# A graph attention kernel: the projection spread in pairs over eight flips with four x buffers, and the final stage's moments and ratios in PSUM

**Profile.** How to read it: one execution, slowest core, us unless ns; L and a number is a source line. 1 busy time by engine, 2 the same in 40 slices (tenths; PEclk the granted TensorE clock), 3 DMA queues, 4 the chain that set the end, 5 groups by cost and what they waited for, 6 DMA issues and landing times.

```text
span 4790.3 us, 89585 instructions
## 1 busy us (share of the span) xinstructions
PE 2971.6 (62%) x17447; PEld 2651.1 (55%) x17448; DVE 3580.3 (75%) x8750; ACT 2916.8 (61%) x8562; POOL 3356.8 (70%) x3388
## 2 busy tenths in 40 slices
PE   1276666666666666666666666666666666666640
PEld 1245555556656566556566666666566666656640
DVE  9977888888888888887666666666666666666678
ACT  8757777777555555555555555555555555555545
POOL 0006777777777777777777777777777777777766
PEclk7588889888888878888888888888888888887875
DMA  1043333333333333333333333333333333333323
GB/s 37 16 124 100 101 101 101 102 101 101 102 101 102 100 99 100 102 100 100 101 105 105 105 105 105 105 105 105 105 105 105 105 105 105 105 104 105 105 85 90
DMA packets 213197, 473.44 MB, mean 99 GB/s; under 512 B 55546, under 2 KB 106230, under 8 KB 212982
## 3 DMA queue, kind: packets, MB, share of 16 engines
q0 software_dynamic: 159360, 435.37, 31.5%
q1 hardware_dynamic: 53622, 35.58, 2.5%
HBM read 451.49 MB, written 19.25 MB: 98 GB/s over the span
## 4 chain that ended last, share of the span: by engine, by line
DVE 26%; DMA 24%; POOL 20%; issue 17%; PE 5%; DVEq 4%; ACT 4%; POOLq 1%; SPq 0%; ACTq 0%
DMA kv<-kv_rows,ring_idx 23%; POOL kv L489 20%; DVE prod L1060 7%; DVE att L1064 7%; DVE acc L1084 3%; DVEq L333 2%; DVE keys L894 2%; DVE wgt L1076 2%; DVE keys L895 2%; DVEq L340 1%; PE psum L805 1%; DVE att L1069 1%; ACT keys L677 1%; PE psum L793 1%; ACT ring_loc L605 1%
## 5 line engine op out<-in xcount | busy, mean ns | idle before, releaser
L489 POOL DMA_INDIRECT kv<-kv_rows,ring_idx x3320 | 3244.5, 977 | 1165.8 <-issue 841.7
L783 PE MATMUL psum<-ident,onehot 128*128 128x128 f32 x3320 | 645.2, 326 | 1213.8 <-ACT onehot L620 1211.5
L1084 DVE TENSOR_TENSOR acc<-acc,psum 128x136 f32 x3320 | 981.3, 296 | 513.3 <-issue 266.0
L805 PE MATMUL psum<-wgt,onehot 128*128 128x136 f32 x6640 | 1239.5, 344 | 173.6 <-DVE acc L1084 154.0
L805 PEld LDWEIGHTS psum<-wgt,onehot 128*128 128x128 f32 x6640 | 1114.2, 245 | 236.8 <-DVE acc L1084 155.9
L793 PE MATMUL psum<-q_nodes,onehotT 128*128 x6640 | 1147.1, 328 | 57.9 <-ACT onehotT L633 36.0
L783 PEld LDWEIGHTS psum<-ident,onehot 128*128 128x128 f32 x3320 | 423.4, 162 | 1368.3 <-ACT onehot L620 1358.3
L793 PEld LDWEIGHTS psum<-q_nodes,onehotT 128*128 128x128 f32 x6640 | 1047.7, 239 | 106.6 <-issue 94.1
L614 ACT ACTIVATE distance<-iota,ring_loc 128x128 bf16<-128x128 bf16 x3320 | 1054.3, 388 | 2.7 <-DVE keys L1048 2.6
L1060 DVE TENSOR_TENSOR prod<-kv,psum 128x512 f32<-128x512 f32 x830 | 569.7, 686 | 543.9 <-DMA kv<-kv_rows,ring_idx 498.4
L633 ACT ACTIVATE onehotT<-psum 128x512 f32<-128x512 f32 x830 | 493.4, 594 | 628.2 <-PE psum L783 625.4
(11 more groups left out here) (110 smaller groups left out, 1190.4 us busy)
## 6 DMA issues: line engine op xcount, KB each, us to landing
kv<-kv_rows,ring_idx POOLq DMA_INDIRECT x3320
kv_rows<-wgt SPq DMA_DIRECT2D x98, 128.0 KB, 1.7
kv<-in_x SPq DMA_DIRECT2D x26, 448.0 KB, 4.5
out<-keys SPq DMA_DIRECT2D x13, 448.0 KB, 3.2
src_later<-in_src SPq DMA_DIRECT2D x1, 859.0 KB, 8.3
keys<-in_dst SPq DMA_DIRECT2D x1, 859.0 KB, 7.9
kv<-in_x SPq DMA_DIRECT2D x2, 384.0 KB, 3.6
acc<-in_src SPq DMA_DIRECT2D x1, 703.5 KB, 4.4
```

Of the source, the lines that this page charges most:

```text
L489: pool.indirect_dma_start(kv[:, j, t, :], None, kv_dram, bass.IndirectOffsetOnAxis(ap=ring_idx[:, j, t:t + 1], axis=0)).then_inc(gathered[ ...
L783: ins = pe.transpose(T_BANK[:, t * P:(t + 1) * P], onehot[:, j % 4, t * P:(t + 1) * P], ident[:, :])
L805: ins = pe.matmul(seg(q, j, t), onehot[:, j % 4, t * P:(t + 1) * P], wgt[:, j % 2, t, :], start=True, stop=True)
L1084: dve.tensor_tensor(a, a, seg(q, j, t), ALU.add).then_inc(acc_done, 1)
```

**Old kernel.**

| what | before |
| --- | --- |
| time, median of three runs | 4798.28 us |
| the profiled execution's own time | 4792.04 us |
| its span | 4790.3 us |
| VectorE busy | 3580.3 us (75%) |
| GpSimd busy | 3356.8 us (70%) |
| TensorE busy | 2971.6 us (62%) |
| ScalarE busy | 2916.8 us (61%) |
| VectorE busy from 300 to 350 us, and from 4700 to 4750 us | 32.49 us, 47.47 us |
| GpSimd busy from 4700 to 4750 us | 34.88 us |
| TensorE's granted clock from 150 to 200, 200 to 250, 250 to 300 us | 0.50, 0.64, 0.87 |

**Reference program.**

```python
q = (embeds[rows] @ qTrans).reshape(e, 8, 16)
k = (embeds[cols] @ kTrans).reshape(e, 8, 16)
v = (embeds[cols] @ vTrans).reshape(e, 8, 16)
att = clip(einsum('ehd,ehd->eh', q, k), -10, 10)
expAtt = exp(att)
attNorm = segment_sum(expAtt, rows)[rows]
att = expAtt / (attNorm + 1e-8)
res = segment_sum((att[:, :, None] * v).reshape(e, 128), rows) + embeds
out = (res - mean(res)) * rsqrt(var(res) + 1e-6) * ln_scale + ln_bias
x = layernorm(x + out)          # eps 1e-5
```

**Change tried.** The projection is cut into portions of 5, 7, 5, 8, 5, 9, 5 and 5 pairs of blocks behind flips 13 to 20, instead of seven pairs behind each of flips 14 to 20. x has four buffers instead of two, each with a semaphore, and a load is issued behind the store of the seventh block in that buffer; TensorE waits for a buffer at its first block. The edges of the second part are loaded ahead of x. In the final stage the means and variances, the reciprocals of the sums' weights and the ratios are kept in PSUM instead of SBUF.

```diff
         junk = (acc[:, COLS[0]:COLS[0] + (COLS[0] + 1) // 2].bitcast(bf16)[:, 0:COLS[0]], junk_later[:, :])
-        xs = kv[:, :, :, :].rearrange("p a b c -> p (a b c)")[:, 0:2 * XC * D].rearrange("p (s b d) -> p s b d", s=2, b=XC)
+        xs = kv[:, :, :, :].rearrange("p a b c -> p (a b c)")[:, 0:4 * XC * D].rearrange("p (s b d) -> p s b d", s=4, b=XC)
         kv_out_buf = wgt[:, :, :, :].rearrange("p a b c -> p (a b c)")[:, 0:4 * KV].rearrange("p (s c) -> p s c", s=4)
...
         w_in, tail_in = sem("w_loaded"), sem("x_tail_loaded")
-        x_in = [sem("x_loaded_0"), sem("x_loaded_1")]
+        x_in = [sem(f"x_loaded_{n}") for n in range(4)]
         settled_p, settled_v = sem("settled_pool"), sem("settled_dve")
...
         COUNTS_AFTER = {1: 7, 2: 2, 3: 7, 4: 3, 5: 7, 6: 4, 7: 7, 8: 5, 9: 7, 10: 5, 11: 7, 12: 6}
-        PROJECT_AT = range(14, 21)
+        PROJECT_AFTER = {13: 5, 14: 7, 15: 5, 16: 8, 17: 5, 18: 9, 19: 5, 20: 5}
+        assert sum(PROJECT_AFTER.values()) == NB // 2
         assert FIRST_COUNTS + sum(COUNTS_AFTER.values()) >= NB - 1
...
+        def moments(u, o):
+
+            return bank(u)[:, 2 * XC * (o // 16):2 * XC * (o // 16 + 1)].rearrange("p (b s) -> p b s", b=XC)
+
+        recip_psum = bank(4)[:, 0:XC * H].rearrange("p (b h) -> p b h", b=XC)
+        ratio_psum = psum[:, 5 * CH:5 * CH + XC * D].rearrange("p (b d) -> p b d", b=XC)
+
         scale_bc = prod[:, 0:D]
...
-            load_x(0, XC, xs, 0, x_in[0])
-            load_x(1, XC, xs, 1, x_in[1])
             load_edges(PARTS[1])
+            for c in range(4):
+                load_x(c, XC, xs, c, x_in[c])
...
                 sp.dma_start(kv_dram[b * P:(b + 1) * P, :], kv_out_buf[:, b % 4, :]).then_inc(kv_out[b % 4], 16)
-                c = b // XC + 2
+                c = b // XC + 4
                 if b % XC == XC - 1 and c < NCH:
-                    sp.wait_ge(xt_psum, b + 1)
-                    load_x(c, XC if c < NCH - 1 else XC - 1, xs, c % 2, x_in[c % 2])
+                    load_x(c, XC if c < NCH - 1 else XC - 1, xs, c % 4, x_in[c % 4])
...
-            def project(g):
-                b0 = g * 2 * XC
-                take_xT(b0)
-                for u in range(XC):
-                    if u < XC - 1:
-                        take_xT(b0 + 2 * u + 2)
-                    take_qkv(b0 + 2 * u)
-
-            t = 1
+            def project(first, pairs):
+                take_xT(2 * first)
+                for u in range(first, first + pairs):
+                    if u + 1 < first + pairs:
+                        take_xT(2 * u + 2)
+                    take_qkv(2 * u)
+
+            t, pair = 1, 0
             for _ in range(FIRST_COUNTS):
...
                     t += 1
-                if n in PROJECT_AT:
-                    project(n - PROJECT_AT[0])
+                if n in PROJECT_AFTER:
+                    project(pair, PROJECT_AFTER[n])
+                    pair += PROJECT_AFTER[n]
             assert t == NB
...
                 act.wait_ge(chain, n)
-                act.activation(stat(u)[:, :, o + 2], stat(u)[:, :, o + 1], ACT.Sqrt, bias=eps[:, small:small + 1]).then_inc(std, 1)
+                act.activation(stat(u)[:, :, o + 2], moments(u, o)[:, :, 1], ACT.Sqrt, bias=eps[:, small:small + 1]).then_inc(std, 1)
...
                         pe.wait_ge(xt_sb, b - 1)
-                    x_b = x_tail[:, :] if b == NB - 1 else kv_flat[:, b % (2 * XC) * D:(b % (2 * XC) + 1) * D]
+                    if b % XC == 0:
+                        pe.wait_ge(x_in[b // XC % 4], 16 * (b // XC // 4 + 1))
+                    x_b = x_tail[:, :] if b == NB - 1 else xs[:, b // XC % 4, b % XC, :]
                     pe.transpose(bank(b % 2)[:, 0:P], x_b, ident[:, :]).then_inc(xt_psum, 1)
...
-            def project(g):
-                pe.wait_ge(x_in[0], 16 * g + 16)
-                pe.wait_ge(x_in[1], 16 * g + 16)
-                b0 = g * 2 * XC
-                turn_x(b0)
-                for u in range(XC):
-                    if u < XC - 1:
-                        turn_x(b0 + 2 * u + 2)
-                    multiply(b0 + 2 * u)
+            def project(first, pairs):
+                turn_x(2 * first)
+                for u in range(first, first + pairs):
+                    if u + 1 < first + pairs:
+                        turn_x(2 * u + 2)
+                    multiply(2 * u)
...
+            pair = 0
             for n in range(len(FLIP_AT)):
...
                         sentinels(PARTS[0], pos)
-                if n in PROJECT_AT:
-                    if n == PROJECT_AT[0]:
+                if n in PROJECT_AFTER:
+                    if pair == 0:
                         pe.wait_ge(w_in, 48)
                         pe.wait_ge(tail_in, 16)
-                    project(n - PROJECT_AT[0])
+                    project(pair, PROJECT_AFTER[n])
+                    pair += PROJECT_AFTER[n]
...
                 for b in range(XC):
-                    ins = dve.bn_aggr(stat(u)[:, b, o:o + 2], stat(u)[:, b, o - 6:o])
+                    ins = dve.bn_aggr(moments(u, o)[:, b, :], stat(u)[:, b, o - 6:o])
                 ins.then_inc(chain, 1)
...
                 dve.wait_ge(inv, c + 1)
-                dve.scalar_tensor_tensor(stat(u)[:, :, o + 4], stat(u)[:, :, o], -1.0, stat(u)[:, :, o + 3],
+                dve.scalar_tensor_tensor(stat(u)[:, :, o + 4], moments(u, o)[:, :, 0], -1.0, stat(u)[:, :, o + 3],
                                          ALU.mult, ALU.mult).then_inc(coef, 1)
...
                     sums = acc[:, bass.ds(c * (XC * WD), XC * WD)].rearrange("p (b w) -> p b w", b=XC)
-                    recip = stat(u)[:, :, 12:12 + H]
                     unit = ones[:, 0:XC * H].rearrange("p (b h) -> p b h", b=XC)
-                    dve.scalar_tensor_tensor(recip, sums[:, :, D:WD], 1e-8, unit, ALU.add, ALU.mult).then_inc(chain_1, 1)
+                    dve.scalar_tensor_tensor(recip_psum, sums[:, :, D:WD], 1e-8, unit, ALU.add, ALU.mult).then_inc(chain_1, 1)
                 if previous:
...
                     dve.wait_ge(chain_1, n1 + 1)
-                    dve.reciprocal(recip, recip).then_inc(chain_1, 1)
+                    dve.reciprocal(recip_psum, recip_psum).then_inc(chain_1, 1)
                 if previous:
...
                     dve.wait_ge(chain_1, n1 + 2)
-                    dve.tensor_tensor(res(u).rearrange("p b (h e) -> p b h e", h=H),
+                    dve.tensor_tensor(ratio_psum.rearrange("p b (h e) -> p b h e", h=H),
                                       sums[:, :, 0:D].rearrange("p b (h e) -> p b h e", h=H),
-                                      recip.unsqueeze(3).to_broadcast([P, XC, H, HD]), ALU.mult).then_inc(chain_1, 1)
+                                      recip_psum.unsqueeze(3).to_broadcast([P, XC, H, HD]), ALU.mult).then_inc(chain_1, 1)
                 if old:
...
                     dve.wait_ge(xf_in[u], 16 * ((0 if i is None else i) + 1) + extra)
-                    dve.tensor_tensor(res(u), res(u), xs4[:, u, :, :], ALU.add).then_inc(chain_1, 1)
+                    dve.tensor_tensor(res(u), ratio_psum, xs4[:, u, :, :], ALU.add).then_inc(chain_1, 1)
                 if new:
...
```

**After the run.** Faster: a run takes 1.0% less time than it did.

The changed kernel takes 4749.66 us (median of four runs, 4747.23 to 4750.75), the kernel before on the same chip 4798.71 (median of four). The ratio is 0.9899, with a 95% interval from 0.9882 to 0.9917: 49 us less. The profiled execution took 4747.23 us, with a span of 4745.5.

What follows compares the result with a forecast made beforehand. VectorE's work was taken to lie on the path in the sort before the first gather and in the final normalisation. Gains of 15 + 22 = 37 us gave 4761 us, range 4741 to 4780.

Steps and rivals of the forecast that it cites:

- 15 us to the sort: Sort before the first gather: VectorE's waits for ScalarE's copies of transposed keys fall from 33.9 to about 19 us.
- 22 us to the final stage: Final normalisation: coefficient products stop waiting for GpSimd, 35 us gross, counted as 22 after late roots and the sum's wait.
- the load wait: Projection during the sort's last flips: six starts waited for the x load, 21.9 us together; four buffers remove this.
- the fit between portions and sort steps: Last flips: the spread fits each portion to its sort steps; a pair costs about 1.6 us, 2.8 or more after a pause.
- 19 were forecast to remain: VectorE's waits at the sort's last flips: 33.9 us falls to about 19, a gain of 15.
- The estimate of 6 us at flip 14: Sort, flip 14: new cost of 6 us, as the portion after flip 13 can start only after the sentinel sums.
- about 1 us at each other flip: Sort's last flips: a flip's own wait of about 1 us stays.
- 5 us of store waits: Sort and projection: some 5 us of store waits remain within the 19 us left.
- the gross gain: Final stage: 28 coefficient products fall from 1.50 to 0.25 us with one operand in PSUM, 28 x 1.25 = 35 us.
- ScalarE's roots: Final stage: the roots then come late, one of two reasons for counting 22 us instead of 35.
- the sum with 1e-8: Final stage: still reads two SBUF operands and can wait for GpSimd instead, the other reason for counting 22 of 35 us.
- The way to be slower: Slow early portion delays flip 14 and later ones by 5 us; sum takes the whole GpSimd wait: about 4810; slower 0.01.

**Why the prediction was right, and two of its terms too small.**

The forecast was 4761 us, faster, with a range of 4741 to 4780 us; the kernel took 4749.66 us, 49 us less than before, where 37 were forecast. Both places were right. The forecast gave 15 us to the sort and 22 us to the final stage; the traces show 21.0 and 28.4, and with either part of the change alone the kernel got 20.6 and 27.5 us faster.

**What brought the earlier start of the main loop.** The cause is that TensorE no longer waits for both x buffers before the first block of a portion. With nothing changed but this (each buffer awaited at its own first block, still two buffers and the old portions, the groups of blocks that are projected between two flips) the kernel got 24.1 us faster, VectorE's waits at the flips fell from 33.9 to 11.2 us, and the first gather came at 349.3 us instead of 371.3. The timeline of the kernel before shows the chain (in brackets: idle time and what ended it):

```profile
240.88 2.77 PE L754 MATMUL psum<-ident,keys 128*128 128x128 f32 x12
242.07 0.43 SPq L382 DMA_DIRECT2D kv<-in_x  x1
...
246.12 0.66 PE L713 MATMUL psum<-ident,kv 128*128 128x128 f32 x2 [2.47 <-issue]
```

The second buffer's load goes out at 242.07 us, behind the store of the portion's last block. TensorE has finished the flip at 243.65 (240.88 + 2.77), the first buffer's load was issued at 232.47, and still no block is turned before 246.12, when the second buffer has arrived. The row says "issue", which is time without a wait that the profile shows, but the program has the wait for both buffers just there. That load took 4.0 us to land, which gives 246.07. Six such waits made 21.9 us. The last, 3.4 us, lies behind the sort's last flip; the five others, 18.5 us, each made a whole portion late, and with it ScalarE's copies for the next flip. The pause cost more than its own length: the first four projection matmuls behind each of these waits took 2.77 us, and 1.46 to 1.93 in the same portions with the wait moved.

TensorE's granted clock doesn't explain the earlier start. In the kernel before its mean was 0.52 from 60 to 200 us and 0.64 from 200 to 250 (0.50 is the lower level of 1.2 GHz, 1.00 the full 2.4). With only the means and variances in PSUM and the projection of before it was 1.00 and 0.95, and the first gather came at 371.3 us all the same; with four buffers, the moved wait and the old portions it was 0.52 and 0.75, and the first gather came at 346.3.

The forecast named the load wait rightly, but gave its end to the four buffers, and the fit between portions and sort steps to the spread over eight flips; it didn't mention the moved wait, which the change also contains. So it forecast the sort's gain from the right wait, but not from the part of the change that removed it. With the moved wait, neither of the two is needed: with four buffers and the old portions the first gather came at 346.3 us and the waits at the flips were 8.6 us; with the new portions and two buffers, 353.8 and 16.0. What four buffers or the new portions would do with the old wait for both buffers, no run shows.

**The terms of the sort.** Of VectorE's 33.9 us of waits at the flips 19 were forecast to remain; it was 12.7. The estimate of 6 us at flip 14 held: VectorE waits 7.0 us there instead of 0.8, because the new portion behind flip 13 can start only after the sentinel sums (small TensorE products for the sort's filler keys, which start at 217.88 us), shortly before flip 14 is due. This is what the spread costs: with the old portions and four buffers the wait there was 0.8 us, the waits together were 4.1 us shorter, and the main loop started 4.0 us earlier. The rest was mis-sized: about 1 us at each other flip and 5 us of store waits were forecast, and the other flips wait 5.7 us in all. ScalarE does wait for stores, 7.0 us in eight cases, all while VectorE still has sort steps to do, so VectorE meets only a part of it: the longest late one, 1.31 us up to 276.64, comes just before the flip whose copies VectorE awaits for 2.39 us. The stores are still on the path (11.5% of the chain that ended last, from 195 to 380 us); how much of the 5.7 us is theirs isn't shown.

**What shortened the final stage.** The cause is the one forecast: VectorE's coefficient product had two operands in SBUF and stood until GpSimd's operation was through. Two findings show it. With all operands left in SBUF and GpSimd's operations cut to 7 elements, the product fell from a mean of 1366 ns to 128. And the first step of the kernel before has one such product that ran while GpSimd was idle and took 0.10 us, while a later one took 1.65 and ended at 4652.64, beside a GpSimd operation that ended at 4652.61. These are lines of its timeline (in brackets: idle time and what ended it):

```profile
4645.37 0.10 DVE L1168 SCALAR_TENSOR_TENSOR keys<-keys 128x7 f32<-128x7 f32 x1
...
4648.39 2.07 POOL L511 TENSOR_TENSOR keys<-keys,prod 128x896 f32<-128x896 f32 x1 [3.93 <-ACT keys L677]
...
4650.54 2.07 POOL L513 TENSOR_TENSOR keys<-keys,kv 128x896 f32<-128x896 f32 x1
...
4650.99 1.65 DVE L1168 SCALAR_TENSOR_TENSOR keys<-keys 128x7 f32<-128x7 f32 x1
```

The Trainium skill says this on its page "SBUF — State Buffer", section "Who interferes with whom": a VectorE instruction with two SBUF inputs contends with a GpSimd instruction that reads SBUF, and one with at most one SBUF input, outside the performance modes that use two ports, doesn't. This case's traces agree: 1366 ns before, 128 without GpSimd's long operations, 163 beside them with one input in PSUM.

**The terms of the final stage.** The 28 coefficient products took 38.3 us before and 4.6 after, so the gross gain was 33.7 us (forecast 35). Of it 13 us were to be lost again by the forecast, to ScalarE's roots, which would come late, and to the sum with 1e-8 (the operation that adds 1e-8 to the sums of the weights). The sum did take over a part, 8.7 us instead of 3.3, so 5.4 us. The roots did not: the reciprocals' waits for ScalarE fell from 10.0 to 7.3 us instead of growing. The term that was mis-sized is this deduction, 13 us where about 5 were lost; the stage gained 28.4 us.

These are the groups of the kernel before (line, engine, operation, shapes, count, busy us, mean ns, idle before and its releaser):

```profile
L1168 DVE SCALAR_TENSOR_TENSOR keys<-keys 128x7 f32<-128x7 f32 x28 | 38.3, 1366 | 0.1
...
L1163 DVE RECIPROCAL keys<-keys 128x7 f32<-128x7 f32 x28 | 5.5, 196 | 10.0 <-ACT keys L672 10.0
...
L1180 DVE SCALAR_TENSOR_TENSOR keys<-acc,ones 128x56 f32<-128x56 f32 x14 | 3.3, 239 | 0.0
```

And these are the ones of the changed kernel:

```profile
L1187 DVE SCALAR_TENSOR_TENSOR psum<-acc,ones 128x56 f32<-128x56 f32 x14 | 8.7, 624 | 0.2
...
L1171 DVE RECIPROCAL keys<-keys 128x7 f32<-128x7 f32 x28 | 5.5, 198 | 7.5 <-ACT keys L679 7.3
L1176 DVE SCALAR_TENSOR_TENSOR keys<-psum,keys 128x7 f32<-128x7 f32 x28 | 4.6, 163 | 0.1
```

Both halves of the final part have a share. With only the moments (means and variances) in PSUM the stage took 134.5 us, 18.3 less than before: the sum then waited for GpSimd, with a mean of 1.27 us instead of 0.24, and GpSimd's product with the scale still waited for VectorE, 2.73 us as against 2.67 before. With the reciprocals and ratios in PSUM too these fell to 0.62 and 2.08 us, and the stage by the other 10 us.

**The way to be slower** that the forecast named needed the sum to take over the whole wait for GpSimd. It took 0.83 us at the longest. In the changed kernel's step at 4681 us it starts at 4681.45, 0.42 us before GpSimd's operation ends; with the reciprocals and ratios left in SBUF it took up to 1.86 us.

**What to carry to other kernels.**

Put a wait for a buffer at the first instruction that reads that buffer; waiting for all buffers at the head of a stage can bring in a load that was issued only when the stage before had ended. Before adding buffers or rearranging the work, move the wait: here that alone brought the whole earlier start. An instruction that takes many times longer than a similar one of its engine, and ends together with an instruction of another engine, may be waiting: the busy time hides it, and taking the other engine's work away tells it from a slow access pattern. When such a wait is removed, look for the next instruction that reads two operands from SBUF, because a part of the wait can move there (here 5.4 of 33.7 us).

**What the runs showed of the hardware.**

- A product of seven elements per partition took up to 1.9 us because it waited for a GpSimd operation, and the trace books all of it as VectorE's busy time: idle before the 28 products was 0.1 us in total.
- GpSimd was held up as well: its 128x896 product with the scale took 2.67 us in the mean before, starting just behind a sum of VectorE's with two SBUF operands, and 2.08 when one of these was in PSUM.
- The sum with 1e-8 writes to PSUM after the change but reads two operands from SBUF, and still waits: it takes 0.19 us at the shortest, 0.83 at the longest and 0.62 in the mean, against 0.21 without GpSimd's long operations. Moving the output was not enough.
- From 60 to 200 us the granted clock of TensorE was 0.52 in the profiled execution before, close to the lower level of 1.2 GHz, and 1.00 after, the full 2.4 GHz, with nearly the same work so far; with the projection of before and a changed final stage it was 1.00 too, so the difference doesn't come from the change. Its matmuls weren't longer for it: 31.59 us busy in 137 of them before, 32.09 us in 135 after. And the first four projection matmuls of the changed kernel took 2.76 us at a granted clock of 1.00 from 220 to 230 us, four later ones 1.56. So this row doesn't explain the pace of these short bursts, and no part of the result is put down to it.
